# Layer 1's queries and keys: one projection per batch, spread over the partitions by transfers

### What is the reference?

```python
# x: (16, 512, 128) f32
xn = layernorm(x)
s = L0_attn(xn)      # 16 heads of 64, one shared key/value head, a null key, causal, then Wout
g = silu(L0_ffn(xn)) # silu(gate) * up, then down, hidden 384
x = x + s * g
xn = layernorm(x)
def L1_attn(x):      # 16 heads of 8, causal
    q, k, v = split(x @ W_qkv + b_qkv, 3)
    att = softmax(where(causal, q @ k.T / sqrt(8), -inf))
    return (att @ v) @ W_proj + b_proj
s = L1_attn(xn)
g = silu(L1_ffn(xn)) # s = x@Win+b; relu(s*W1+b1) weighted by W2, then Wout
x = x + s * g
```

### What does the change do?

`prep1` comes once per batch. Its 128 output rows are all of the queries (then all of the keys), ordered head in group, dimension, group, with no copies: three matmuls for queries and three for keys. ScalarE writes the rounded lead, VectorE the rest, into tiles that share room with `o1`. Then eight transfers per batch fill the stacked tiles of all four groups: copy r goes to partitions r, r+4, r+8 and so on, 2 KB in each of four groups; the fourth row (zeros for queries, -1 for keys) comes from a tile that GpSimd writes at the start. SyncE issues those of the queries, ScalarE those of the keys, each after the batch's projection is drained; TensorE's first layer 1 scores of a batch wait for all eight. The stacked tiles of batch 0 get four groups instead of two. The weight table shrinks from 1,024 to 256 columns, with the bias tables; a mask moves to another table; and the list of steps with its banks is written anew, with another set of idle matmuls (`warm`) at its end, 5 where there were 3.

```diff
-        qk_lead, qk_rest = sb("qk_lead", [P, 2, NG, P], F32R), sb("qk_rest", [P, 2, NG, P], F32R)
+        qk_lead, qk_rest = sb("qk_lead", [P, 2, P], F32R), sb("qk_rest", [P, 2, P], F32R)
...
+        fourth = sb("fourth", [P, 2, P], F32R)
...
-        q1_st = sb("q1_st", [P, 2, T], F32R), q_two[:, 0:NG]
-        k1_st = sb("k1_st", [P, 2, T], F32R), q_max[:, 0:NG]
-        cut1 = sb("cut1", [P, T], F32R)[:], q_two[:, NG]
...
+        qk1_lead, qk1_rest = [o[:, 0:2].bitcast(F32R) for o in o1], [o[:, 2:4].bitcast(F32R) for o in o1]
...
+        def spread_rows(queue, i, n):
+
+            dst, parts = ((q1_st[i], (qk1_lead[i], qk1_rest[i], qk1_lead[i])), (k1_st[i], (qk1_lead[i], qk1_lead[i], qk1_rest[i])))[n]
+            queue.dma_start(dst[3:P:4, :, :].bitcast(F32), fourth[:, n, :].unsqueeze(1).broadcast_to([P, NB, P]).bitcast(F32)).then_inc(q1_spread[i], 16)
+            for r, src in enumerate(parts):
+                queue.dma_start(dst[r:P:4, :, :].bitcast(F32), src[:, n, :].bitcast(F32)).then_inc(q1_spread[i], 16)
...
+                elif kind == "prep1":
+                    sp.wait_ge(fourth_made, 1 + GH)
+                    sp.wait_ge(drained("prep1", "k", 0), after(i, "prep1", "k", 0))
+                    sp.wait_ge(drained("prep1", "q", 0), after(i, "prep1", "q", 0))
+                    sp.sem_inc(passed, 1)
+                    spread_rows(nc.sync, i, 0)
...
-                        sp.dma_start(q1_st[i][24:P:32, g % groups1[i], :].bitcast(F32),
+                        sp.dma_start(q1_st[i][3:P:32, g % groups1[i], :].bitcast(F32),
...
+                nc.gpsimd.memset(fourth[:].bitcast(F32), 0.0).then_inc(fourth_made, 1)
+                pool.wait_ge(fourth_made, 1)
+                for j in range(GH):
+                    nc.gpsimd.memset(fourth[32 * j:32 * j + 4, 1, :].bitcast(F32), -1.0).then_inc(fourth_made, 1)
...
-                    g = stp[1]
                     for n, which in enumerate("qk"):
-                        act.wait_ge(filled("prep1", which, g), nth(i, "prep1", which, g))
-                        ps = bank("prep1", which, g)
-
-                        if n == 1:
-                            act.wait_ge(drained("prep1", "q", g), after(i, "prep1", "q", g))
-                        elif g >= 1:
-                            act.wait_ge(drained("prep1", "k", g - 1), after(i, "prep1", "k", g - 1))
-                        nc.scalar.activation(cut1[i], ps[:], ACT.Identity,
-                                             scale=R("lowmask")[:, n:n + 1],
-                                             bias=R("bqk_low")[:, NG * n + g:NG * n + g + 1]).then_inc(lead_made[1], 1)
+                        name = ("prep1", which, 0)
+                        act.wait_ge(filled(name), nth(i, name))
+                        nc.scalar.activation(qk1_lead[i][:, n, :], bank(name)[:], ACT.Identity, bias=R("bqk")[:, n:n + 1]).then_inc(lead_made[1], 1)
+                    act.wait_ge(fourth_made, 1 + GH)
+                    act.wait_ge(drained("prep1", "k", 0), after(i, "prep1", "k", 0))
+                    spread_rows(nc.scalar, i, 1)
...
+                    if n == 0 and i == 0:
+                        act.wait_ge(q1_spread[0], 8 * 16)
...
+                    if layer == 1:
+                        dve.wait_ge(drained("out0"), after(i, "out0"))
...
-                    deep = groups1[i]
-
-                    if g >= deep:
-                        dve.wait_ge(drained("st", 1, g - deep, 2, GH - 1), after(i, "st", 1, g - deep, 2, GH - 1))
-                    for n, (which, dst) in enumerate((("q", q1_st[i][:, g % deep, :]), ("k", k1_st[i][:, g % deep, :]))):
+                    for n, which in enumerate("qk"):
+                        name = ("prep1", which, 0)
                         dve.wait_ge(lead_made[1], flow.lead[stp, i] - 1 + n)
-                        v.scalar_tensor_tensor(dst, bank("prep1", which, g)[:], R("bqk")[:, NG * n + g:NG * n + g + 1],
-                                               cut1[i].bitcast(F32), ALU.add, ALU.subtract).then_inc(drained("prep1", which, g), 1)
+                        v.scalar_tensor_tensor(qk1_rest[i][:, n, :], bank(name)[:], R("bqk")[:, n:n + 1], qk1_lead[i][:, n, :].bitcast(F32),
+                                               ALU.add, ALU.subtract).then_inc(drained(name), 1)
...
-                        three(bank(name)[:], qk_lead[:, n, g], qk_rest[:, n, g], x_lead[i][:],
+                        three(bank(name)[:], qk_lead[:, n], qk_rest[:, n], x_lead[i][:],
...
-                    for name in flow.distinct(i, stp + (0,), ("prep1", "k", g)):
-                        pe.wait_ge(drained(name), after(i, name))
+                    if g == 0 and u == 0:
+                        pe.wait_ge(q1_spread[i], 8 * 16)
```

More of the change, by code:

```diff
@@ L54 @@
 _at = 0
-for _name, _n in [("ident", P), ("wkv", P), ("vs", P), ("maskq", T), ("maskk", P), ("onehot", NG * 32), ("lowmask", 2),
-                  ("bqk", 2 * NG), ("bqk_low", 2 * NG), ("wv", P), ("bv", P), ("wp", P), ("win", P),
+for _name, _n in [("ident", P), ("wkv", P), ("vs", P), ("maskq", T), ("onehot", NG * 32),
+                  ("bqk", 2), ("wv", P), ("bv", P), ("wp", P), ("win", P),
                   ("bin", 1), ("w1", NE), ("b1", NE), ("w2", NE * 32), ("b2", 1), ("wo1", P)]:
@@ L62 @@
 RES0 = RES["onehot"][1]
-STG = {"wq": (0, 1024), "nullsel": (1024, 2048), "qk": (2048, 3072), "sel": (3072, 4096), "exp": (4096, 5120), "wqt": (5120, 6144)}
+STG = {"wq": (0, 1024), "nullsel": (1024, 2048), "qk": (2048, 2304), "sel": (2304, 3328), "exp": (3328, 4352), "wqt": (4352, 5376)}
 KOFF = (0, 512, 896, 1152)
@@ L107 @@
 ORDER = steps("""
[L108 to L152, removed]
+    ln.0@0 heat.12.0@0:7 cut.0@0 nx.0@0 heat.3.1@0:6 xt.0@0:5 cut.4@0 cut.1@0 kv@0:2 prep0.0@0:6 qn@0:1 sm.0.0.0@0:06
@@ new lines @@
+    prep0.1@0:3 vs@0:0 sm.0.1.0@0:42 sm.0.0.1@0:13 sm.0.1.1@0:04 null@0:5 sm.0.0.2@0:52 sm.0.1.2@0:60 max.0.0@0
+    gate.0@0:3 up.0@0:4 ln.0@1 mt.0.0@0:1 prep0.2@0:0 prep0.3@0:3 sm.0.2.0@0:75 st.0.0.0@0:1 sm.0.2.1@0:02
+    st.0.1.0@0:6 sm.0.3.0@0:34 st.0.0.1@0:7 st.0.1.1@0:6 st.0.2.0@0:0 st.0.0.2@0:5 sm.0.3.1@0:32 st.0.2.1@0:6
+    st.0.1.2@0:0 sm.0.2.2@0:75 st.0.3.0@0:3 sm.0.3.2@0:57 st.0.3.1@0:2 max.0.1@0 gate.1@0:1 st.0.2.2@0:6 up.1@0:7
+    prep0.4@0:3 mt.0.1@0:0 st.0.3.2@0:1 cut.3@0 sm.0.4.0@0:42 sm.0.4.1@0:65 av0.0.0@0:7 prep0.5@0:3 av0.1.0@0:0
@@ new lines @@
+    av0.0.1@0 sm.0.5.0@0:12 sm.0.5.1@0:56 av0.1.1@0 den.0@0:4 st.0.4.0@0:2 st.0.4.1@0:7 st.0.5.0@0:1 sm.0.4.2@0:23
+    st.0.4.2@0:7 st.0.5.1@0:0 st.0.6.0@0:1 st.0.6.1@0:6 st.0.5.2@0:7 sm.0.5.2@0:02 max.0.2@0 st.0.7.0@0:3 st.0.6.2@0:3
+    st.0.7.1@0:6 st.0.7.2@0:7 prep0.6@0:3 av0.2.0@0:6 sm.0.6.0@0:27 av0.2.1@0 mt.0.2@0:0 prep0.7@0:2 sm.0.6.1@0:65
+    gate.2@0:3 av0.3.0@0:1 sm.0.7.0@0:02 av0.3.1@0 sm.0.6.2@0:73 den.1@0 sm.0.7.1@0:60 st.0.8.0@0:5 st.0.8.1@0:7
+    nx.0@1 st.0.9.0@0:1 st.0.8.2@0:3 st.0.9.1@0:7 sm.0.7.2@0:60 st.0.9.2@0:5 st.0.10.0@0:3 st.0.10.1@0:6 st.0.11.0@0:0
@@ new lines @@
+    up.2@0:6 max.0.3@0 st.0.10.2@0:0 xt.0@1:3 av0.4.0@0:6 st.0.11.1@0:0 st.0.11.2@0:2 mt.0.3@0:3 down@0:1 prep0.0@1:5
+    av0.5.0@0:3 av0.4.1@0 av0.5.1@0 den.2@0 st.0.12.0@0:0 st.0.13.0@0:5 st.0.12.1@0:3 st.0.13.1@0:1 st.0.12.2@0:6
+    st.0.14.0@0:5 st.0.13.2@0:3 st.0.14.1@0:7 st.0.15.0@0:5 st.0.15.1@0:0 st.0.14.2@0:6 st.0.15.2@0:2 kv@1:3
+    gate.0@1:2 av0.6.0@0:1 prep0.1@1:6 av0.6.1@0 sm.0.0.0@1:73 av0.7.0@0:0 sm.0.0.1@1:61 av0.7.1@0 sm.0.0.2@1:52
+    sm.0.1.0@1:73 up.0@1:6 den.3@0 denc@0 vs@1:2 lt@0:3 gate.1@1:7 prep0.2@1:0 sm.0.1.1@1:35 rt@0:1 sm.0.1.2@1:63
@@ new lines @@
+    up.1@1:7 max.0.0@1 norm.0@0:1 norm.1@0:3 sm.0.2.0@1:20 mt.0.0@1:4 prep0.3@1:7 out0.0@0:1 norm.2@0:4 out0.1@0
+    norm.3@0:6 st.0.0.0@1:4 norm.4@0:7 st.0.0.1@1:6 st.0.0.2@1:2 sm.0.3.0@1:45 out0.2@0 norm.5@0:4 st.0.1.0@1:3
+    st.0.2.0@1:6 st.0.1.1@1:2 st.0.2.1@1:4 st.0.1.2@1:6 norm.6@0:5 norm.7@0:0 st.0.3.0@1:2 sm.0.2.1@1:63 out0.3@0
+    st.0.2.2@1:0 prep0.4@1:6 sm.0.3.1@1:32 out0.4@0 out0.5@0 st.0.3.1@1:7 sm.0.2.2@1:03 sm.0.3.2@1:56 out0.6@0
+    st.0.3.2@1:7 gate.2@1:3 sm.0.4.0@1:02 max.0.1@1 out0.7@0 prep0.5@1:7 av0.0.0@1:2 ln.1@0 av0.1.0@1:5 sm.0.4.1@1:67
@@ new lines @@
+    av0.0.1@1 mt.0.1@1:1 sm.0.5.0@1:23 av0.1.1@1 sm.0.4.2@1:60 nx.1@0 den.0@1:4 sm.0.5.1@1:61 st.0.4.0@1:5
+    st.0.4.1@1:7 st.0.5.0@1:2 sm.0.5.2@1:53 st.0.5.1@1:7 st.0.4.2@1:0 st.0.5.2@1:2 st.0.6.0@1:6 max.0.2@1 xt.1@0:3
+    st.0.6.1@1:2 prep0.6@1:7 st.0.6.2@1:6 st.0.7.0@1:5 av0.2.0@1:2 sm.0.6.0@1:73 st.0.7.1@1:1 st.0.7.2@1:0 mt.0.2@1:6
+    av0.2.1@1 sm.0.6.1@1:03 prep1.0@0:76 prep0.7@1:5 sm.0.6.2@1:21 av0.3.0@1:3 av0.3.1@1 sm.0.7.0@1:75 den.1@1
+    sm.0.7.1@1:37 st.0.8.0@1:1 st.0.8.1@1:0 st.0.9.0@1:2 st.0.8.2@1:5 st.0.10.0@1:3 sm.0.7.2@1:06 st.0.9.1@1:7
@@ new lines @@
+    st.0.9.2@1:3 sm.1.0.0@0:6027 st.0.10.1@1:3 max.0.3@1 v1@0:5 st.0.11.0@1:3 s1@0:0 up.2@1:6 st.0.11.1@1:3
+    st.0.10.2@1:1 mt.0.3@1:0 st.0.11.2@1:7 sm.1.0.1@0:3601 av0.4.0@1:7 av0.5.0@1:5 av0.4.1@1 av0.5.1@1 sm.1.0.2@0:7203
```

(53 more changed lines are left out.)

17 lines of the change are left out of this document (5 added, 12 removed).

### What did one profiled run look like?

How to read it: one execution, slowest core, us unless ns; L and a number is a source line. 1 busy time by engine, 2 the same in 40 slices (tenths; PEclk the granted TensorE clock), 3 DMA queues, 4 the chain that set the end, 5 groups by cost and what they waited for, 6 DMA issues and landing times. The chain is left out here.

```text
span 317.6 us, 5830 instructions; the slowest of 8 cores (313.7 to 317.6 us)
## 1 busy us (share of the span) xinstructions
PE 288.1 (91%) x1976; PEld 182.6 (57%) x1976; DVE 206.3 (65%) x733; ACT 182.3 (57%) x364; POOL 96.0 (30%) x138
## 2 busy tenths in 40 slices
...
GB/s 161 284 286 90 183 86 67 4 133 2 1 68 66 0 71 66 0 135 2 80 55 0 3 4 0 0 3 2 0 3 2 0 1 4 0 4 0 3 3 66
DMA packets 8045, 15.40 MB, mean 48 GB/s; under 512 B 1232, under 2 KB 2256, under 8 KB 8016
## 3 DMA queue, kind: packets, MB, share of 16 engines
...
...
## 5 line engine op out<-in xcount | busy, mean ns | idle before, releaser
L852 DVE CUSTOM_DVE_ANT_0 bank<-bank,res 128x384 f32<-128x384 f32 (+3 forms) x256 | 117.9, 523 | 24.5 <-PE bank L1122 10.9
L634 ACT ACTIVATE probs<-bank 128x512 f32<-128x512 f32 (+1 forms) x96 | 45.9, 530 | 25.4 <-PE bank L1153 24.9
L647 ACT ACTIVATE probs<-bank 128x384 f32<-128x384 f32 (+1 forms) x96 | 42.2, 540 | 4.5 <-PE bank L1168 4.3
L1152 PE MATMUL bank<-q_two,k_lead 128*128 128x256 f32 (+2 forms) x128 | 43.4, 354 | 0.9 <-DVE rowmax L852 0.5
L473 POOL TENSOR_SCALAR_AFFINE_SELECT probs<-probs 128x256 f32<-128x256 f32 x64 | 24.2, 407 | 59.5 <-ACT probs L634 59.4
L1206 PE MATMUL bank<-probs,v 128*64 128x256 f32 (+3 forms) x256 | 39.3, 441 | 0.1
L1153 PE MATMUL bank<-q_max,k_rest 128*128 128x256 f32 (+2 forms) x128 | 39.3, 324 | 0.0
L534 ACT ACTIVATE o<-bank 128x512 f32<-128x512 f32 x24 | 14.5, 604 | 39.9 <-PE bank L1206 21.0
L487 POOL TENSOR_TENSOR key_sum<-key_sum,probs 128x512 f32<-128x512 f32 (+1 forms) x32 | 32.2, 1005 | 2.5
L1152 PEld LDWEIGHTS bank<-q_two,k_lead 128*128 128x128 f32 x128 | 24.0, 188 | 11.1 <-issue 5.8
L487 POOL TENSOR_TENSOR key_sum<-probs 128x768 f32<-128x768 f32 x16 | 29.3, 1831 | 1.7
...
## 6 DMA issues: line engine op xcount, KB each, us to landing
...
q_max<-q_max SPq DMA_DIRECT2D x16, 256.0 KB, 2.4
...
x_b<-x_dram SPq DMA_DIRECT2D x2, 256.0 KB, 10.0
...
out<-x_b SPq DMA_DIRECT2D x2, 256.0 KB, 2.0
```

The source lines that it names most:

```text
L634: nc.scalar.activation(probs0[:, h % GH, a:b], ps[:, 0:b - a], ACT.Exp, scale=float(D0) ** -0.5).then_inc(drained(stp), 1)
L647: nc.scalar.activation(probs1[i][:, j, a:b], ps[:, 0:b - a], ACT.Exp, scale=float(D1) ** -0.5).then_inc(drained(name), 1)
L852: last = v.tensor_tensor_reduce(ps[:, at:at + w], ps[:, at:at + w], R("maskq")[:, T - w:T], 1.0, -3e38, ALU.add, ALU.max, (rowmax0, rowmax ...
L1152: mm(ps[:, o], k_lead[:, ks], queries(q_two[:, slot(h)], qs), start=True, stop=False)
```

### How long did it take before?

| what | before |
|---|---|
| time, median of 3 runs | 322.01 us (320.59 to 325.9) |
| profiled execution: its time, span of its slowest core | 319.33 us, 317.6 us |
| TensorE matmul busy | 288.1 us, 91% |
| VectorE busy | 206.3 us, 65% |
| ScalarE busy | 182.3 us, 57% |
| GpSimd busy | 96.0 us, 30% |
| granted TensorE clock, 8 cores | 0.936 to 0.957 |

### Faster or slower?

Change in run time: +4.5%.

The kernel took 335.63 us, median of 4 runs (334.91 to 336.49), against 321.53 us of the kernel before on the same chip: ratio 1.045, 95% interval 1.0407 to 1.0493. It is 4.5% slower, where I forecast 307 us. In some executions of any of these kernels the cores of a die have a lower granted clock and the time is some per cent longer; the ratios and their intervals leave those out, so they differ a little from the quotients of the medians.

The account below looks back on a forecast made before the run. It took TensorE to bound the kernel where the change acts, with short waits on VectorE and ScalarE. 322.0 - 14.2 (TensorE) - 3 (chains, VectorE) + 2 (uncovered transfer, late rows) = 306.8 us; predicted 307, range 299 to 315.

Parts of the forecast that it names:

- 17 us of gain: Whole kernel: 14.2 us less on TensorE, plus about 3 us from shorter chains and VectorE's lighter work.
- 2 us of cost: Layer 1 and layer 0: an uncovered transfer for batch 1 and late rows cost about 2 us.
- The forecast's way to the slower side: Spreads contend, 20 us per batch, covered only to 8; TensorE loses 12 us twice; about 329 us; over 2% slower, chance 0.03.
- Landing: Eight 256 KB transfers per batch, before layer 1's scores: one lands in 2.4 us alone; most expected covered by other work.
- My 8 to 12 us from projection to first score: Layer 1, each batch: estimated time for eight transfers over two queues, from projection to the first score.
- The 17.7 us of TensorE time: Layer 1 projections: sixteen fall to four, removing three quarters of 23.6 us; 80 per cent, 14.2 us, counted as gain.
- VectorE and ScalarE's work: Projection's follow-up steps: VectorE loses 9.0 us, ScalarE 9.3 us and its four-link alternation with VectorE on one scratch tile.
- the forecast's 3 us for it: Layer 1 projection: shorter chains and VectorE's 9.0 us less work give about 3 us more gain.
- The forecast's own ground: Where the change acts: TensorE bounds the kernel, busy 16.9 and 16.3 of 20 us in two stretches.

### Why was the prediction wrong?

**The main cause: ScalarE's issues.** The forecast counted the transfers only by their landing and gave their issue no term. The change has ScalarE issue the four key transfers of each batch. They hold it for 4.05 us (244.18 to 248.23) and 4.16 us (166.70 to 170.86). ScalarE works in order: the activation behind them waited, and TensorE stood idle 3.5 and 3.1 us for its result. With all eight transfers issued by SyncE, and nothing else changed, the kernel took 325.48 us instead of 335.63, so about 10 of the 14.1 us lost hang on who issues them (1.0141 instead of 1.045 times the kernel before). From a batch's projection to its first scores it took 16.3 us (batch 0) and 16.9 us (batch 1) with ScalarE's issues, 11.4 and 12.1 with SyncE's, and 10.4 and 7.5 before the change. The two idle times are 6.6 us of the 10. Behind the first of them the clock is 0.83 instead of 1.00 for 10 us, with starts 0.42 us apart instead of 0.24; how the rest divides was not tried. The same edit takes the transfers off the second queue, and each then lands in 3.2 us instead of 4.9 (medians); but what TensorE's two long waits ended on was a result of ScalarE or of VectorE behind it, and not a landing.

This was the largest step that failed, and not the only one: without ScalarE's issues the kernel is still 1.4% slower than before, where the forecast had 17 us of gain against 2 us of cost. The forecast's way to the slower side named contention and late landing, and not the issue.

**Landing.** I expected most of it to be covered. That was nearly right: with SyncE's issues TensorE waited 0.5 us for it in batch 0 and 1.3 us in batch 1. The eight transfers took about 7 us for batch 1 (first issue at 237.55 us, DMA engines busy until about 244.8). My 8 to 12 us from projection to first score were right for that kernel (11.4 and 12.1 us) and too short for the change as made (16.3 and 16.9). What I left out is that batch 1 had needed only 7.5 us before (231.2 to 238.7): even with SyncE's issues its first scores come 4.6 us later behind the projection.

**The 17.7 us of TensorE time were mis-sized.** I took three quarters of the busy sums of the projection's matmuls, 542, 468 and 463 ns each, and counted 80 per cent of that, 14.2 us, as gain. Such durations overlap: three in a row of the kernel before begin at 234.95, 235.18 and 235.42 us, and where fifteen idle ones of the same shape were put into TensorE's second gap, they began at 246.45 us and the next matmul at 250.02. One takes 0.24 us of the stream at the full clock, so 36 are worth about 8.5 us; at the lower level, with starts 0.42 us apart (231.78 and 232.20 us), about 15 us. The Trainium skill, "TensorE: Matmul & The Clock Gate", section "Back-to-back issue gap", gives for an isolated matmul 512/2.4 + 2.5 = 216 ns and 512/1.2 = 427 ns; the trace has 235 and about 420, so it agrees within a tenth. For a stream of them it has about 131 ns, which this trace does not show; the 235 ns measured here are used.

**And the clock took back what was left, in batch 1 at least.** The forecast's sum had no term for the granted clock. From 240 to 300 us it fell from 0.91 to 0.67 on the slowest core (over the eight cores it is 0.83 to 0.91 before and 0.67 to 0.77 after). With SyncE issuing it was still 0.72. With the old order of steps, where the work can be laid side by side, the stretch from batch 1's first scores to the last projection took 76.8 us at a clock of 0.78, against 73.8 us at 0.93 before, although three projections of six matmuls are gone from it. Eighteen idle matmuls put into the kernel with SyncE's issues, as many as the change took from batch 1, raised its clock from 0.72 to 0.86, and the time stayed: 1.0145 (1.0074 to 1.0216) against 1.0141 times the kernel before. So in that stage eighteen matmuls more or less are worth nothing that could be measured. That this holds for the removed ones too is argued: the idle ones wait for nothing and stand in other places. What is left in the stage is many short matmuls of 32 rows between waits, and with dense ones among them TensorE ran less at 1.2 GHz.

**VectorE and ScalarE's work.** Right in size: VectorE's second steps fell from 12.0 to 2.9 us, ScalarE's first steps from 12.4 to 2.8. No gain from it is visible, and the forecast's 3 us for it have no run behind them. I read the profile as TensorE bounding the stage: VectorE's busy time from 240 to 300 us fell from 42.9 to 37.2 us while TensorE's stayed at 52. That is a reading and not shown. The forecast's own ground, TensorE busy for 16.9 and 16.3 of 20 us, was weak: VectorE had 16.4 and 16.8, and busy times of matmuls overlap.

**The order.** The forecast gave the new order of steps no term, and it is not the main cause: the change with the old order took 333.13 us, 1.0383 times the kernel before instead of 1.045, and the intervals overlap. Its later start (first scores at 22.1 instead of 16.2 us, since ScalarE waits for the feed-forward weights and scales them ahead of the keys) gave back 2.4 us in the kernel after when that step was moved, within the uncertainty, and none with SyncE's issues (325.76 against 325.48 us).

**Still open.** With ScalarE's issues gone the kernel remains 1.4% slower than before. The longer way from projection to scores and the clock are both seen; how the remaining 4 us divide between them was not tried, nor whether the old order would do better with SyncE's issues.
